# The third slot of VectorE: the adapter's first normalisation behind the second attention's row maximum and the output copy

## The chip, the cores and the metric

The kernel runs on one core of a Trainium2 chip, as one launch. The metric is device time in microseconds; lower is better. The profiled execution is a run of its own, with its own time.

## The reference

The input x holds 8 entries of 128 tokens by 128 features, f32. Two blocks follow one another, each added to x:

```python
x = x + attn(cond(x, type_idx))              # cond: relu experts, 3 shared + 2 picked, gated; attn: 16 heads of 64
x = x + ffn(cond2(x, language_ids))          # both per entry
# cond2, the adapter
h = relu(x @ W1[lang] + b1[lang]);  x = x + (h @ W2[lang] + b2[lang])
x = (x - mean) * rsqrt(var + 1e-5) * gamma[lang] + beta[lang]
# ffn
x = x + causal_attention(layernorm(x, ln1_w))   # 16 heads of 8
x = x + moe(layernorm(x, ln2_w))                # top 2 of 8 experts, gelu
```

All weights are inputs. The output has the shape of x.

## The kernel before, in words

Each engine runs an instruction stream of its own, written out by hand; semaphores tie the streams together, and an engine that waits holds back all that stands behind in its stream. The entries go through a software pipeline. After a first part (shared and picked experts) come 14 steps, and in a step the engines work on several entries at once: entry `pn` (step + 1) is projected to q, k and v of the first attention, `n1` (step) has its scores, `c1` (step - 1) its values and output, `a` (step - 2) goes through the adapter and the q, k, v of the second attention, `n2` (step - 4) and `c2` (step - 5) have the scores and values of the second attention, and `r` (step - 6) goes to the router. From step 8 on the MoE's units (`moe`, lines 738 and 720 on PE, 1154 on DVE) are put in between. Counting starts at 0, so the fifth step of the text is step 4.

A step has four slots, g = 0 to 3, one for each group of four heads, and a tail. PE (TensorE) does in a slot, in this order: the transposes of c1's probabilities (line 597), the scores of n1 (585), a quarter of pn's projection (569), the values of c1's group g - 1 (612), then the same for the second attention: transposes (597), scores of n2 (`score2`, 662 and 665), values (677). The tail has the rest of the values and of the projection (572), the transpose of the adapter's y (643), and the output product of c1 (621).

DVE (VectorE) has, by slot, the row maximum of n1 (`rowmax(0, ...)`, line 1075) and the reciprocals of the sums (`inverse`, 1081), in slots 2 and 3 the copies of k out of PSUM (`evac_k`, 1091, which PE's next projection waits for), the row maximum and reciprocals of n2 (`rowmax(1, ...)`), and in slot 2 the copy of the first half of c1's values (`evac_o(c1, 0)`, 1099, which the values of the third group on PE wait for). The adapter lies across the slots: slot 1 has the sum and its variance (1211, 1102 to 1104), slot 2 the first normalisation (1107, 1189, 1190) and the variance of its result, slot 3 the second one (1107, 1217). `link` makes DVE wait for its own instruction. In the tail stands the copy of the second half (`evac_o(c1, 1)`, 1099), which line 621 waits for.

ACT (ScalarE) takes the exponentials (`exponentials`, line 880, four instructions a group and a read of the sum behind each), each group behind its row maximum, and the copies of transposed probabilities (889). POOL (GpSimd) multiplies a group's 128x512 probabilities by their reciprocals (`normalise`, 412) as soon as `inverse` is done, first attention and then second in each slot, and raises the variances to the power -1/2 (417), for the first normalisation behind slot 0's and for the second behind slot 1's normalise.

```python
if n2 is not None:
    rowmax(1, n2, g)
    if g:
        inverse(1, n2, g - 1)
```

Of the kernel before, what the change touches and what calls it, by code (L numbers as in the profile page):

```python
# [16 lines left out]
ALU = mybir.AluOpType  # L17
# [13 lines left out]
def build_program(nc, x, itype, ilang, exp_wi, exp_wo, sh_wi, sh_wo, gate_vecs, gate_w1, gate_w2,  # L31
# [15 lines left out]
    with ExitStack() as ctx:  # L47
        def sb(name, shape, dt=F32):
            return ctx.enter_context(nc.sbuf_tensor(name, shape, dt))

        def sem(name):
            return ctx.enter_context(nc.semaphore(name))
# [21 lines left out]
        agam = [sb(f"agam{i}", [P, D]) for i in range(2)]  # L74
        abet = [sb(f"abet{i}", [P, D]) for i in range(2)]
# [58 lines left out]
        x3, xn, xg, yn, y_s, u2, zn, z_s = (eT[:, i] for i in range(B))  # L134
        u_all, acc, zT = sT[:, 0], sT[:, 1], sT[:, 2]
# [52 lines left out]
        var_done, rstd_done, y_done, yT_done = sem("var_done"), sem("rstd_done"), sem("y_done"), sem("yT_done")  # L188
        u_done, qk_done, v_done, split_done = sem("u_done"), sem("qk_done"), sem("v_done"), sem("split_done")
# [48 lines left out]
        def at_step(s):  # L238
            return [e if 0 <= e < B else None for e in (s + 1, s, s - 1, s - 2, s - 4, s - 5, s - 6)]
# [725 lines left out]
        def _(dve):  # L965
            v = nc.vector
            steps = [0]

            def link(ins):
                steps[0] += 1  # L970
                ins.then_inc(dve_chain, 1)
                dve.wait_ge(dve_chain, steps[0])
# [72 lines left out]
            def relus(k):  # L1045
                for n in range(first_use[k], first_use[k] + uses[k]):
                    if n % 2:
                        relu(n)
# [46 lines left out]
            def evac_o(b, half):  # L1095
                dve.wait_ge(pv_done[0], NG * b + 2 * half + 2)
                if b:
                    dve.wait_ge(wo_done, b)
                v.tensor_copy(oT1[:, 4 * half:4 * half + 4, :], b_out1[:, :]).then_inc(oT_done, 1)  # L1099

            def variance(k, src, done):
                link(v.bn_stats(stat[:, k, :], src))
                link(v.bn_aggr(mv[:, k, :], stat[:, k, :]))
                v.tensor_scalar(veps[:, k:k + 1], mv[:, k, 1:2], EPS, None, ALU.add).then_inc(done, 1)

            def standardise(k, dst, src):
                link(v.tensor_scalar(dst, src, mv[:, k, 0:1], rstd[:, k:k + 1], ALU.subtract, ALU.mult))
# [63 lines left out]
            for step in range(n_steps):  # L1171
                pn, n1, c1, a, n2, c2, r = at_step(step)
                if step == 2:
                    gate_products(1)
                for g in range(NG):
                    slot = NG * step + g
                    if n1 is not None:
                        rowmax(0, n1, g)
                        if g:
                            inverse(0, n1, g - 1)  # L1180
                    if a is not None and g == 0:
                        dve.wait_ge(f1_mm, 5 * a + 1)
                        v.tensor_copy(x2T[:, :], b_adapt[:, 0:P]).then_inc(x2T_done, 1)
                    if pn is not None and g >= 2:
                        evac_k(pn, g - 2)
                    if a is not None and g == 2:
                        dve.wait_ge(rstd_done, 2 * a + 1)
                        standardise(0, xn[:, :], x3[:, :])
                        link(v.tensor_tensor(xg[:, :], xn[:, :], agam[a % 2][:, :], ALU.mult))
                        v.tensor_tensor(u_all[:, a, :], xg[:, :], abet[a % 2][:, :], ALU.add).then_inc(u_done, 1)  # L1190
                        dve.wait_ge(u_done, a + 1)
                        variance(1, u_all[:, a, :], var_done)
                    if slot in up_in_slot:
                        relus(up_in_slot[slot])
                    if slot in down_in_slot:
                        job_out(down_in_slot[slot])
                    if step == 2 and g == 0:
                        gate_max(1)
                        gate_norm(1)
# [4 lines that stand above are left out]
                    if slot in combine_in_slot:  # L1204
                        combine(combine_in_slot[slot])
                    if c1 is not None and g == 2:
                        evac_o(c1, 0)
                    if a is not None and g == 1:
                        dve.wait_ge(f1_mm, 5 * a + 3)
                        dve.wait_ge(x2b_done, a + 1)  # L1210
                        link(v.tensor_tensor(x3[:, :], b_adapt[:, 256:384], x2b[:, :], ALU.add))
                        variance(0, x3[:, :], var_done)
                    if a is not None and g == 3:
                        dve.wait_ge(rstd_done, 2 * a + 2)
                        standardise(1, yn[:, :], u_all[:, a, :])
                        dve.wait_ge(ld_ffn, 80)
                        v.tensor_tensor(y_s[:, :], yn[:, :], ln1_bc[:, :], ALU.mult).then_inc(y_done, 1)
                    if r is not None and g == 1:
                        dve.wait_ge(rstdz_done, r + 1)
                        standardise(2, zn[:, :], u2[:, :])  # L1220
                        v.tensor_tensor(z_s[:, :], zn[:, :], ln2_bc[:, :], ALU.mult).then_inc(z_done, 1)
                    if g == 0 and step in weights_at:
                        router_weights(weights_at[step])
                    moe_adds(step, g)
                if n1 is not None:
                    inverse(0, n1, NG - 1)
                if c1 is not None:
                    evac_o(c1, 1)
                if n2 is not None:
                    inverse(1, n2, NG - 1)  # L1230
                if c2 is not None:
                    dve.wait_ge(pv_done[1], NG * (c2 + 1))
                    v.tensor_copy(oT2[:, :], b_out2[:, 0:P]).then_inc(oT2_done, 1)
                if a is not None:
                    dve.wait_ge(f1_mm, 5 * a + 4)
                    v.tensor_copy(yT[:, :], b_adapt[:, 384:512]).then_inc(yT_done, 1)
                if c1 is not None:
                    dve.wait_ge(wo_done, c1 + 1)
                    dve.wait_ge(xbo_done, 1)
                    v.tensor_tensor(x2[:, c1, :], b_out1[:, 0:D], xbo[:, c1, :], ALU.add).then_inc(x2_done, 1)  # L1240
                moe_adds(step, "a")
                if r is not None:
                    dve.wait_ge(zT_psum, r + 1)
                    v.tensor_copy(zT[:, r, :], b_out2[:, 256:384]).then_inc(zT_done, 1)
                if a is not None:
                    dve.wait_ge(f1_mm, 5 * a + 5)
                    if a >= 2:
                        dve.wait_ge(split_done, 2 * (a - 1))
                    v.tensor_copy(qk2[a % 2][:, :, :], b_adapt[:, 0:2 * P]).then_inc(qk_done, 1)
                    if a >= 4:  # L1250
                        dve.wait_ge(pv_done[1], NG * (a - 3))
                    dve.wait_ge(pad_done, 6)
                    v.tensor_copy(v2_heads(v2[a % 4]),
                                  b_adapt[:, 2 * P:3 * P].rearrange("p (j g d) -> p g j d", j=HG, g=NG)).then_inc(v_done, 1)
                moe_adds(step, "b")
                if r is not None and r % GM == GM - 1:
                    router_shift(r // GM)
                moe_adds(step, "c")
                if c2 is not None:
                    dve.wait_ge(out2_psum, c2 + 1)  # L1260
                    if c2:
                        dve.wait_ge(acc_init, c2)
                    v.tensor_tensor(u2[:, :], b_out2[:, 128:256], u_all[:, c2, :], ALU.add).then_inc(u2_done, 1)
                    dve.wait_ge(u2_done, c2 + 1)
                    variance(2, u2[:, :], varz_done)
                if r is not None and r % GM == GM - 1:
                    router_picks(r // GM)
                moe_adds(step, "d")
# [29 lines left out]
```

## Time and profile before

| what | us |
|---|---|
| median of 3 runs | 368.93 (365.77 to 368.98) |
| profiled execution | 369.58 |
| its span in the trace | 367.6 |
| PE busy | 333.4 |
| DVE busy | 203.5 |
| ACT busy | 197.9 |
| POOL busy | 116.6 |

The profiled execution takes 1.98 us more than its span: what lies around the first and last instruction. Busy times are sums over the span, so they tell which engine has most work, not which wait ends a stage. The timeline has a row for an instruction, or for a run of equal ones, with its start, the time from its start to its end, and the idle time before it with what ended it. A row that starts where the one before ends shows no bracket. A start plus its time may lie a little past the next start, since records overlap.

### The profile page before, as it was taken

To read this page: it belongs to the slowest core of one execution; us is meant where nothing else is said; L and a number is where in the kernel's file an instruction comes from. 1 tells how busy PE (TensorE), PEld (TensorE's weight loads), DVE (VectorE), ACT (ScalarE), POOL (GpSimd) and SP (SyncE) were. 2 spreads that over 40 slices of the span, in tenths; PEclk is the share of its full clock that TensorE was granted. 3 is DMA by queue.
4 is the path that set the end of the run, shared out by engine and by line. 5 is a ranking of instruction groups with operands and counts; after the bars stand their busy time and mean duration, and the time that the engine had idled before them with its cause. 6 is when DMAs were issued, how large, how long until landed. Compare 5 with 4: busy or idle time off the path is not lost.

```text
span 367.6 us, 7268 instructions
## 1 busy us (share of the span) xinstructions
PE 333.4 (91%) x2372; PEld 257.2 (70%) x2388; DVE 203.5 (55%) x606; ACT 197.9 (54%) x697; POOL 116.6 (32%) x171
## 2 busy tenths in 40 slices
PE   6999999999999789798898999979998889989896
PEld 5457856567797667576676876658677677767786
DVE  1522243625244875849559487676755885653643
ACT  1221123254554626467497576884748587956241
POOL 2050200012112224445645546664235443320100
PEclk9899999999999999999999999998999999989989
DMA  4995560510015012213041130411302241000000
GB/s 130 314 335 163 176 179 1 153 57 0 2 17 213 0 28 80 56 49 69 17 110 28 44 70 21 110 27 44 66 0 70 42 92 32 1 16 0 18 0 16
DMA packets 47658, 26.12 MB, mean 71 GB/s; under 512 B 22789, under 2 KB 44165, under 8 KB 47493
## 3 DMA queue, kind: packets, MB, share of 16 engines
q1 hardware_dynamic: 47188, 25.58, 25.8%
q8 instruction: 20, 0.33, 0.4%
q14 instruction: 18, 0.14, 0.1%
q10 hardware_dynamic: 432, 0.08, 0.1%
HBM read 21.97 MB, written 3.67 MB: 70 GB/s over the span
## 4 chain that ended last, share of the span: by engine, by line
PE 66%; DVE 14%; ACT 10%; issue 7%; DMA 2%; SPq 0%; DVEq 0%; ACTq 0%
PE bank L720 7%; PE bank L585 7%; PE bank L489 6%; PE bank L569 6%; PE bank L507 6%; PE bank L597 5%; PE bank L738 5%; PE bank L621 5%; PE bank L519 4%; PE bank L493 4%; PE bank L572 3%; ACT prob L880 3%; DVE negmax L1075 3%; DVE k L1091 2%; PE bank L612 2%
## 5 line engine op out<-in xcount | busy, mean ns | idle before, releaser
L1075 DVE TENSOR_REDUCE negmax<-bank 128x4 f32<-128x512 f32 x64 | 44.1, 689 | 39.8 <-PE bank L585 24.2
L412 POOL TENSOR_TENSOR prob<-prob,rinv 128x512 f32<-128x512 f32 x32 | 33.3, 1042 | 93.3 <-DVE rinv L1081 93.2
L880 ACT ACTIVATE prob<-bank,negmax 128x128 f32<-128x128 f32 x128 | 45.0, 364 | 25.5 <-DVE negmax L1075 25.5
L889 ACT ACTIVATE probT<-bank 128x512 f32<-128x512 f32 x64 | 37.8, 594 | 4.4 <-PE bank L597 4.2
L585 PE MATMUL bank<-k,q 128*128 128x256 f32 x128 | 34.1, 388 | 2.9 <-ACT prob L880 2.8
L738 PE MATMUL bank<-hid_all,xTw 128*128 128x128 f32 x256 | 35.8, 285 | 0.4 <-ACT xTw L908 0.4
L908 ACT ACTIVATE xTw<-bank 128x512 f32<-128x512 f32 x32 | 18.9, 597 | 31.8 <-PE bank L720 27.7
L738 PEld LDWEIGHTS bank<-hid_all,xTw 128*128 128x128 f32 x256 | 32.5, 195 | 4.6 <-issue 3.5
L720 PE MATMUL bank<-sT,hid_all 128*128 128x256 f32 x128 | 34.8, 410 | 0.3 <-ACT xTw L908 0.3
L989 DVE TENSOR_SCALAR hid_all<-bank 128x512 f32<-128x512 f32 x20 | 13.7, 691 | 32.8 <-PE bank L489 18.7
L1154 DVE SCALAR_TENSOR_TENSOR sT<-bank,wtok,sT 128x128 f32<-128x128 f32 x64 | 19.4, 345 | 19.2 <-PE bank L738 19.2
L585 PEld LDWEIGHTS bank<-k,q 128*128 128x128 f32 x128 | 22.0, 190 | 8.2 <-ACT prob L880 5.0
L720 PEld LDWEIGHTS bank<-sT,hid_all 128*128 128x128 f32 x128 | 23.9, 202 | 4.5 <-ACT xTw L908 1.5
L880 ACT ACTIVATE ew<-bank,negmax 128x128 f32<-128x128 f32 x64 | 22.7, 373 | 7.0 <-DVE negmax L1075 6.9
L412 POOL TENSOR_TENSOR ew<-ew,rinv 128x512 f32<-128x512 f32 x16 | 16.7, 1044 | 29.6 <-DVE rinv L1081 29.6
L880 ACT ACTIVATION_READ_ACCUMULATOR prob<-bank,negmax 128x1 f32 x128 | 26.0, 203 | 0.0
L880 ACT ACTIVATE sw<-bank,negmax 128x128 f32<-128x128 f32 x64 | 22.7, 378 | 5.1 <-DVE negmax L1075 5.1
L489 PE MATMUL bank<-xT,sw 128*128 128x512 f32 x48 | 24.0, 644 | 0.8 <-ACT hid_all L833 0.7
L902 ACT ACTIVATE v<-bank 128x512 f32<-128x512 f32 x16 | 9.6, 598 | 26.4 <-PE bank L572 26.4
L412 POOL TENSOR_TENSOR sw<-sw,rinv 128x512 f32<-128x512 f32 x16 | 16.7, 1043 | 22.0 <-DVE rinv L1081 21.9
L612 PE MATMUL bank<-probT,v 128*64 128x128 f32 x256 | 20.4, 284 | 3.5 <-DVE oT L1099 3.4
L1091 DVE COPY k<-bank 64x512 f32<-64x512 f32 x32 | 21.9, 684 | 2.6 <-PE bank L569 1.4
(151 smaller groups left out, 665.1 us busy)
## 6 DMA issues: line engine op xcount, KB each, us to landing
ew<-in_L_cond_expert_wi SPq DMA_DIRECT2D x8, 512.0 KB, 4.0
ew<-in_L_cond_expert_wo SPq DMA_DIRECT2D x8, 512.0 KB, 5.3
k_dram<-pieces SPq DMA_DIRECT2D x24, 96.0 KB, 1.7
ew<-q_dram SPq DMA_DIRECT2D x24, 96.0 KB
ew<-k_dram SPq DMA_DIRECT2D x24, 96.0 KB
hid_all<-in_L_ffn_w SPq DMA_DIRECT2D x1, 1024.0 KB, 4.9
sw<-in_L_cond_share_wi SPq DMA_DIRECT2D x3, 256.0 KB, 4.8
sw<-in_L_cond_share_wo SPq DMA_DIRECT2D x3, 256.0 KB, 5.7
```

What stands on the lines that cost most here:

```text
L412: g.tensor_tensor(part, part, rinv[t][b % 2][:, heads].unsqueeze(2).broadcast_to([P, HG, P]), ALU.mult).then_inc(norm_done[t], 1)
L489: last = mm(hidden_bank(n)[:, :], swi[:, i, j * P:(j + 1) * P], xT[:, grp * GB:(grp + 1) * GB, :], start=True, stop=True)
L507: last = mm(shared_bank(si)[:, :], swo[:, i, c, :], hid[n % 8][:, :], start=(c == 0), stop=(c == FC - 1))
L569: last = mm(b_proj[:, c * P:(c + 1) * P], w[:, ch * P:(ch + 1) * P], cT[:, b, :], start=True, stop=True)
L585: last = mm(b_score[0][:, c * 256:(c + 1) * 256], q1[b % 2][:, ch, :], k1[b % 2][:, ch, :, :], start=True, stop=True)
L612: last = mm(b_out1[odd * DH1:(odd + 1) * DH1, (ch % 4) * P:(ch % 4 + 1) * P], v1[b % 2][:, head * DH1:(head + 1) * DH1], probT[0][m % 2][: ...
L720: last = mm(hidden_moe(n)[:, c * GM * P:(c + 1) * GM * P], mw1[:, (e * MC + c) * P:(e * MC + c + 1) * P], zT[:, g * GM:(g + 1) * GM, :], s ...
L738: last = mm(moe_bank(k)[:, bb * P:(bb + 1) * P], hM[k % 4][:, (c * GM + bb) * P:(c * GM + bb + 1) * P], mw2[:, e * MC + c, :], start=(c == ...
L880: last = a_(prob[t][b % 2][:, head, :], shown, ACT.Exp, bias=negmax[t][b % 2][:, head:head + 1], accum_out=rowsum[t][b % 2][:, head:head + 1])
L889: a_(probT[t][m % 2][:, :, :], b_probT[t][:, :], ACT.Copy).then_inc(pT_done[t], 1)
L1075: v.tensor_reduce(negmax[t][b % 2][:, g * HG:(g + 1) * HG], shown[:, :].rearrange("p (h k) -> p h k", h=HG), AX.X, ALU.max, negate=True).t ...
L1091: last = v.tensor_copy(k1[b % 2][rows, 4 * half:4 * half + 4, odd, :], b_proj[rows, :].rearrange("p (c k) -> p c k", c=4))
```

## The change

The adapter's first normalisation with its variance, six DVE instructions, is taken from behind `evac_k` of slot 2 and put behind `evac_o(c1, 0)`. With it go its wait for `rstd_done` and its signals `u_done` and `var_done`. No other engine's stream is changed. It runs in the eight steps from 2 to 9. In steps 2 and 3 there is no n2, and in step 9 no c1, so there only one of the two is passed.

```diff
                     if pn is not None and g >= 2:
                         evac_k(pn, g - 2)
-                    if a is not None and g == 2:
-                        dve.wait_ge(rstd_done, 2 * a + 1)
-                        standardise(0, xn[:, :], x3[:, :])
-                        link(v.tensor_tensor(xg[:, :], xn[:, :], agam[a % 2][:, :], ALU.mult))
-                        v.tensor_tensor(u_all[:, a, :], xg[:, :], abet[a % 2][:, :], ALU.add).then_inc(u_done, 1)
-                        dve.wait_ge(u_done, a + 1)
-                        variance(1, u_all[:, a, :], var_done)
                     if slot in up_in_slot:
                         relus(up_in_slot[slot])
...
                     if c1 is not None and g == 2:
                         evac_o(c1, 0)
+                    if a is not None and g == 2:
+                        dve.wait_ge(rstd_done, 2 * a + 1)
+                        standardise(0, xn[:, :], x3[:, :])
+                        link(v.tensor_tensor(xg[:, :], xn[:, :], agam[a % 2][:, :], ALU.mult))
+                        v.tensor_tensor(u_all[:, a, :], xg[:, :], abet[a % 2][:, :], ALU.add).then_inc(u_done, 1)
+                        dve.wait_ge(u_done, a + 1)
+                        variance(1, u_all[:, a, :], var_done)
```

DVE in step 4, slot 2 and the start of slot 3, before. `negmax1` and `rinv1` belong to the second attention, `negmax0` and `rinv0` to the first; `k1` is evac_k, `oT1` evac_o, `agam0` and `abet0` are gamma and beta, `bank2` to `bank6` are PSUM.

```order
L1091 COPY k1_1<-bank0 64x4x128 x2
L1107 TENSOR_SCALAR eT<-eT,mv,rstd 128x128
L1189 TENSOR_TENSOR eT<-eT,agam0 128x128
L1190 TENSOR_TENSOR sT<-eT,abet0 128x128
L1102 BN_STATS stat<-sT 128x6
L1103 BN_AGGR mv<-stat 128x2
L1104 TENSOR_SCALAR veps<-mv 128x1
L1075 TENSOR_REDUCE negmax1_0<-bank3 128x4
L1081 RECIPROCAL rinv1_0<-rowsum1_0 128x4
L1099 COPY oT1<-bank6 128x512
L1075 TENSOR_REDUCE negmax0_0<-bank2 128x4
L1081 RECIPROCAL rinv0_0<-rowsum0_0 128x4
```

The same place with the change:

```order
L1091 COPY k1_1<-bank0 64x4x128 x2
L1075 TENSOR_REDUCE negmax1_0<-bank3 128x4
L1081 RECIPROCAL rinv1_0<-rowsum1_0 128x4
L1099 COPY oT1<-bank6 128x512
L1107 TENSOR_SCALAR eT<-eT,mv,rstd 128x128
L1204 TENSOR_TENSOR eT<-eT,agam0 128x128
L1205 TENSOR_TENSOR sT<-eT,abet0 128x128
L1102 BN_STATS stat<-sT 128x6
L1103 BN_AGGR mv<-stat 128x2
L1104 TENSOR_SCALAR veps<-mv 128x1
L1075 TENSOR_REDUCE negmax0_0<-bank2 128x4
L1081 RECIPROCAL rinv0_0<-rowsum0_0 128x4
```

The three rows negmax1, rinv1 and oT1 stand directly behind the copy of k, and the six of the adapter behind them, just ahead of the first attention's next row maximum; slot 3's rows stay where they were.

DVE in step 9, slots 1 to 3, before. `sT<-bank0,wtok,sT` is the MoE's sum (line 1154).

```order
L1154 SCALAR_TENSOR_TENSOR sT<-bank0,wtok,sT 128x128 x2
L1107 TENSOR_SCALAR eT<-eT,mv,rstd 128x128
L1189 TENSOR_TENSOR eT<-eT,agam1 128x128
L1190 TENSOR_TENSOR sT<-eT,abet1 128x128
L1102 BN_STATS stat<-sT 128x6
L1103 BN_AGGR mv<-stat 128x2
L1104 TENSOR_SCALAR veps<-mv 128x1
L1075 TENSOR_REDUCE negmax1_1<-bank2 128x4
L1081 RECIPROCAL rinv1_1<-rowsum1_1 128x4
L1154 SCALAR_TENSOR_TENSOR sT<-bank0,wtok,sT 128x128 x2
L1075 TENSOR_REDUCE negmax1_1<-bank3 128x4
```

The same place with the change:

```order
L1154 SCALAR_TENSOR_TENSOR sT<-bank0,wtok,sT 128x128 x2
L1075 TENSOR_REDUCE negmax1_1<-bank2 128x4
L1081 RECIPROCAL rinv1_1<-rowsum1_1 128x4
L1107 TENSOR_SCALAR eT<-eT,mv,rstd 128x128
L1204 TENSOR_TENSOR eT<-eT,agam1 128x128
L1205 TENSOR_TENSOR sT<-eT,abet1 128x128
L1102 BN_STATS stat<-sT 128x6
L1103 BN_AGGR mv<-stat 128x2
L1104 TENSOR_SCALAR veps<-mv 128x1
L1154 SCALAR_TENSOR_TENSOR sT<-bank0,wtok,sT 128x128 x2
L1075 TENSOR_REDUCE negmax1_1<-bank3 128x4
```

Here only negmax1 and rinv1 pass the six rows; the MoE's sum still stands behind all eight.

## Rows read from the trace of the kernel before

**Rows 1.** The page's chain that ended last, shares by engine.
```profile
PE 66%; DVE 14%; ACT 10%; issue 7%; DMA 2%; SPq 0%; DVEq 0%; ACTq 0%
```
**Rows 2.** Timeline of DVE, fifth step: start us, us, engine, line, operation, [idle before <-releaser].
```profile
168.21 1.39 DVE L1091 COPY k<-bank 64x512 f32<-64x512 f32 x2 [0.17 <-issue]
...
169.64 0.35 DVE L1107 TENSOR_SCALAR eT<-eT,mv,rstd 128x128 f32<-128x128 f32 x1
...
171.40 0.69 DVE L1075 TENSOR_REDUCE negmax<-bank 128x4 f32<-128x512 f32 x1
...
172.09 0.66 DVE L1099 COPY oT<-bank 128x512 f32<-128x512 f32 x1
...
172.67 0.68 DVE L1075 TENSOR_REDUCE negmax<-bank 128x4 f32<-128x512 f32 x1
...
175.35 0.17 DVE L1081 RECIPROCAL rinv<-rowsum 128x4 f32<-128x4 f32 x1
...
175.78 1.01 DVE L1217 TENSOR_TENSOR eT<-eT,ln_bc 128x128 f32<-128x128 f32 x1
...
176.80 0.65 DVE L1099 COPY oT<-bank 128x512 f32<-128x512 f32 x1
```
**Rows 3.** Timeline of PE, fifth step.
```profile
168.87 0.39 PE L665 MATMUL bank<-ew 72*128 72x128 bf16 x4 [0.16 <-issue]
...
172.80 0.66 PE L612 MATMUL bank<-probT,v 128*64 128x128 f32 x8 [0.99 <-DVE oT L1099]
...
177.60 2.02 PE L621 MATMUL bank<-wo_s,oT 128*128 128x128 f32 x16 [0.42 <-DVE oT L1099]
```
**Rows 4.** Timeline of POOL, fifth step.
```profile
172.25 1.04 POOL L412 TENSOR_TENSOR ew<-ew,rinv 128x512 f32<-128x512 f32 x1 [3.09 <-DVE rinv L1081]
...
175.59 1.05 POOL L412 TENSOR_TENSOR ew<-ew,rinv 128x512 f32<-128x512 f32 x1 [0.78 <-DVE rinv L1081]
```
**Rows 5.** Timeline, tenth step: line 1107 on DVE beside line 412.
```profile
289.61 1.21 DVE L1107 TENSOR_SCALAR eT<-sT,mv,rstd 128x128 f32<-128x128 f32 x1
```
**Rows 6.** Timeline of POOL, tenth step.
```profile
289.69 1.04 POOL L412 TENSOR_TENSOR sw<-sw,rinv 128x512 f32<-128x512 f32 x1
```
**Rows 7.** Timeline of PE, sixth step.
```profile
192.97 0.39 PE L665 MATMUL bank<-ew 72*128 72x128 bf16 x4
...
201.23 2.02 PE L621 MATMUL bank<-wo_s,oT 128*128 128x128 f32 x16
```
**Rows 8.** Timeline of DVE, sixth step, copy of the second half.
```profile
200.43 0.65 DVE L1099 COPY oT<-bank 128x512 f32<-128x512 f32 x1
```
**Rows 9.** Timeline of DVE, ninth step, start of the six instructions.
```profile
263.24 0.34 DVE L1107 TENSOR_SCALAR eT<-eT,mv,rstd 128x128 f32<-128x128 f32 x1
```
**Rows 10.** Timeline of DVE, eighth step.
```profile
238.38 0.32 DVE L1107 TENSOR_SCALAR eT<-eT,mv,rstd 128x128 f32<-128x128 f32 x1
...
238.73 1.01 DVE L1189 TENSOR_TENSOR eT<-eT,agam 128x128 f32<-128x128 f32 x1
...
243.84 0.69 DVE L1075 TENSOR_REDUCE negmax<-bank 128x4 f32<-128x512 f32 x1 [1.10 <-PE bank L665]
```
**Rows 11.** Timeline of PE, eighth step.
```profile
238.87 0.39 PE L665 MATMUL bank<-ew 72*128 72x128 bf16 x4
...
246.70 3.49 PE L621 MATMUL bank<-wo_s,oT 128*128 128x128 f32 x16 [0.43 <-DVE oT L1099]
```
**Rows 12.** Timeline of PE, ninth and tenth steps.
```profile
263.91 0.39 PE L665 MATMUL bank<-ew 72*128 72x128 bf16 x4
...
285.39 0.39 PE L665 MATMUL bank<-ew 72*128 72x128 bf16 x4
...
292.07 0.30 PE L693 MATMUL bank<-ident,eT 128*128 128x128 f32 x1 [0.55 <-DVE oT L1233]
```
**Rows 13.** Timeline of DVE, ninth step, last row maximum.
```profile
268.00 0.69 DVE L1075 TENSOR_REDUCE negmax<-bank 128x4 f32<-128x512 f32 x1 [1.26 <-PE bank L665]
```
**Rows 14.** Windows view: PE, PEld, DVE, ACT, POOL busy; granted clock, DMA, GB/s.
```profile
246.00:249.00 3.00, 2.57 (x13) 2.41 (x14) 1.11 (x4) 1.99 (x6) 2.04 (x2) 0.66 0.05 13
```

## The prediction

> **What bounds the kernel now.** I read the page's chain first: 66% of the span is PE, 14% DVE, 10% ACT [rows 1]. So the kernel is bound by PE for most of a step and is handed to other engines in stretches. The chain in order of time shows which: from slot 2 of a step to its tail it changes from PE to row maxima, exponentials and copies. So I read the timelines of all engines there, once for each step that the change touches (2 to 9).
>
> In step 4, DVE works without a gap from the copy of k at 168.21 to the end of the second half's copy at 176.80 + 0.65 = 177.45 [rows 2], and PE's output product starts at 177.60, 0.15 behind it, after 0.42 idle [rows 3]. Whatever order DVE has inside this stretch, the product starts 0.15 us behind its last instruction. Step 5 ends in the same way although no idle time is shown: the copy ends at 200.43 + 0.65 = 201.08 [rows 8] and the product starts at 201.23 [rows 7], again 0.15 later. So in these steps the length of DVE's stretch sets the end, and earlier row maxima alone give nothing.
>
> **What the change gives to the engines that wait.** The six instructions take 171.40 - 169.64 = 1.76 us [rows 2]. In step 4 the second attention's scores are ready at 168.87 + 0.39 = 169.26 [rows 3], so its row maximum can start at 169.64 instead of 171.40: its exponentials come 1.76 us earlier, and its multiplication on POOL too. The copy of the first half comes 1.76 us earlier as well, and PE's values at 172.80, which waited 0.99 for it [rows 3], can start about 1 us earlier. But the first attention's next row maximum, at 172.67 [rows 2], stays where it is: as many instructions stand ahead of it as before. The copy of k, the last row maximum, the second normalisation and the copy for the output product stand behind that. PE's 0.99 therefore becomes idle time further on. ACT is no way round it: the first attention's last exponentials stand behind that row maximum, and the product waits for DVE anyway. The gain in steps 2 to 6 is thus 0. In steps 2 and 3 only the output copy moves, POOL has no work that meets the six instructions, and their effect is 0 both ways.
>
> **What the change costs: DVE and POOL exclude each other.** Line 1217, a two-input operation that takes 0.29 us elsewhere, takes 1.01 us in step 4 [rows 2]: it starts at 175.78, while POOL multiplies from 175.59 to 176.64 [rows 4], and ends 0.15 us behind POOL. POOL's multiplication starts 0.24 us behind the reciprocal (175.35 to 175.59) [rows 2, 4]. Line 1107 itself is held in step 9: 1.21 us [rows 5] instead of 0.32 to 0.35 [rows 2, 10], ending at 290.82, 0.09 behind POOL's end at 289.69 + 1.04 = 290.73 [rows 6]. The Trainium skill (SBUF — State Buffer, Who interferes with whom) says the same: the pair of ports that the two engines share is an exclusive lock, and tensor_scalar and two-input operations can want it, while tensor_reduce never does. By that rule the operation of line 1107 is held as a whole; if only the two-input ones were, line 1189 would be held for its last 0.1 us (to 171.68 in place of 171.58 in the working that follows), each of steps 4 to 8 would cost 0.10 and not 0.36, and the sum would be near 0.1. The trace agrees with the rule in [rows 5].
>
> Before, POOL is idle for 3.09 us up to 172.25, waiting for the reciprocal [rows 4]; the six instructions run in just this hole. With the change the reciprocal goes ahead of them. Step 4: row maximum 169.64, reciprocal 0.61 later at 170.25 (as a row maximum with its reciprocal take before the next start), POOL from 170.49 to 171.53. The copy starts 0.69 behind the row maximum (171.40 to 172.09), at 170.33, and line 1107 0.58 later (172.09 to 172.67), at 170.91 [rows 2]. Unhindered it would end at 171.26; held, at 171.53 + 0.09 = 171.62. Cost: 0.36 us, on DVE's closed stretch. The other five meet no POOL work.
>
> Terms by step, each read against what ends the step:
> - Step 4: +0.36.
> - Step 5: the scores of the second attention are ready only at 192.97 + 0.39 = 193.36 [rows 7]; the row maximum would start at 193.39 where the six started at 193.26, so DVE waits 0.13. With 0.36: +0.49.
> - Step 6: the same pattern with a wait of 0.10: +0.46.
> - Step 7: no k is copied here, and line 1189 is now held (1.01 us) by POOL's multiplication for the first attention [rows 10]. DVE would wait for the scores until 238.87 + 0.39 = 239.26 [rows 11], 0.91 us after 238.38 where line 1107 starts now; the 0.72 of line 1189 goes, 0.36 comes, and the net delay up to the next row maximum is some 0.6. But the last row maximum idles 1.10 us for PE [rows 10], whose scores come earlier now that they wait neither for the output copy nor for late exponentials. It starts at about 243.26 instead of 243.84. Two of POOL's multiplications then stand back to back from 243.41 to 245.45, line 1217 ends 0.15 behind, and the product starts 0.75 later at 246.35 instead of 246.70 [rows 11]: -0.35.
> - Step 8: DVE waits for scores from 263.24, where line 1107 starts now [rows 9], to 263.91 + 0.39 = 264.30 [rows 12], 1.09 us with the signal, plus 0.36. Against that stands the idle time of 1.26 before the last row maximum [rows 13]; what is left is +0.13 (the row starts overlap a little less).
> - Step 9: the row maximum starts at 285.39 + 0.39 + 0.03 = 285.81 [rows 12], POOL at 286.66. Line 1107 starts at 286.50, ahead of POOL, and the two-input line behind it is held by 0.72. The MoE's sum comes 1 us late, and PE's next unit with it, but line 1107's wait of 0.9 in slot 3 [rows 5] partly goes. The transpose of z at 292.07 [rows 12] comes +0.26.
>
> Sum: 0.36 + 0.49 + 0.46 - 0.35 + 0.13 + 0.26 = **+1.35 us**. Against the profiled execution's 369.58 (span 367.6 and 1.98 around it) that is 370.93. That execution was 0.65 above the median of 368.93; by the median the changed kernel takes 368.93 + 1.35 = 370.28, or 0.37% more. The unknown is how long a hold lasts: its ends are 0 (POOL is done when line 1107 comes) and 0.89 a step (1.21 - 0.32, [rows 5, 10]). I take 0.36 because start times, not a typical value, give it. Over the five steps 4 to 8 the ends make the sum -0.4 to +4.0.
>
> **Delays elsewhere.** POOL's power for the second normalisation waits for the six instructions, now 2.1 us later. Behind it stands the multiplication for the first attention's third group, needed by PE only a step later; and the second normalisation comes at 175.4, so 2 us are left. In steps 2 to 8 nothing else waits for `u_done` soon; the adapter's loads are two entries ahead.
>
> **The rivals.**
> A: the earlier row maximum reaches the end of the step, and the kernel gains. For it: PE's values waited 0.99 us for the copy [rows 3]. Against it: [rows 2, 3] show DVE closed. If the 1.76 came through in the five steps 4 to 8 it would be 8.8 us, 360.1. More likely a part comes through: with no hold, and the product as early as PE itself could be, a step gains the 0.42 us that PE is idle before it [rows 3], five of them 2.1: 366.8.
> B: the hold is there but is hidden, since PE or ACT end the steps after all, and DVE's last copy has room. Then the terms of steps 4 to 6 fall to 0 and steps 7 to 9 cancel: 368.9.
> C, the other side, and worse than my case: POOL wins the pair in each touched step for its whole multiplication. The point from which it decides is a reciprocal that comes within 0.2 us of line 1107 in place of 0.66 ahead, as happens if DVE finds the output copy already behind it or waits for scores. Each step 4 to 8 then loses 0.89 in place of 0.36, 2.6 more: 372.9.
> D: PE's clock. At 246 to 249 us the granted clock has a mean of 0.66, that is 1.2 GHz for most of the stretch [rows 14], and the output product takes 3.49 instead of 2.02 us [rows 3, 11], 1.47 more. The product's start moves against the clock's changes in every step, so one such stretch may come or go: 368.8 or 371.8. Ahead of the slow product PE was idle for 0.43 us [rows 11]; in step 4 it was idle for 0.99 and 0.42 and the product ran at full clock, in 2.02 us [rows 3], so I see no trend.
>
> **How the numbers follow.** My case, the hold with about +1.35: 0.50. B: 0.16. A: 0.12, of which 0.03 for a large gain. C: 0.10. D on top of it: 0.12, half each way. About 1% (3.7 us) is what a measurement of this kernel can tell from no change. Faster by over that takes the large gain or a part of A with a clock stretch less: 0.06. Slower by over that takes 372.6, so C, or my case with a clock stretch more: 0.13. The rest, 0.81, is within 1%. The range reaches down to A's part, with a little below it, 366.6, and up to C, 372.9.
>
> **What would show it.** Right: in steps 4 to 6 line 1107 of the first normalisation takes about 0.7 us and ends 0.1 behind a multiplication of POOL; exponentials of the second attention's third group start 1.6 to 1.8 us earlier within the step; PE no longer waits in slot 3 for the output copy, but as long later on for k or the output product; DVE's time from the copy of k to the last output copy grows by about 0.4. Wrong: line 1107 at 0.35, or PE's output product starting earlier in the step although DVE's stretch is no shorter.

## The result, and the profile after

The changed kernel takes 371.42 us (median of 21 executions, 368.33 to 373.44), the kernel before in the same comparison 367.28 (363.87 to 369.47). The ratio is 1.0115, 95% interval 1.0092 to 1.0139: slower by 1.15%, or 4.2 us. Forecast were 370.3 us and +1.35, and within 1% of the kernel before as the likeliest outcome with 0.81; slower by over 1% had 0.13. The size of the loss is three times the one forecast. That the time lies in the range given is luck: the kernel before took 1.65 us less in this comparison than the 368.93 us from which the forecast starts. From 368.93 a loss of 1.15% leads to 373.2 us, above the range's end of 372.9. The ratios here and below leave out the few executions that took over 1.5% more than the fastest of their kernel; the times at 1.2 GHz are over all executions.

The profiled execution of the changed kernel took 371.49 us, its span 369.5. Its chain by engine, against [rows 1]:

```profile
PE 68%; DVE 16%; issue 7%; ACT 6%; DMA 1%; SPq 0%; DVEq 0%; ACTq 0%
```

ACT's share fell from 10 to 6%: the exponentials did leave the chain, in steps 5 and 6 among others. The shares of PE and DVE each grew by two points. DVE in step 4, against [rows 2] (start, us, engine, line, operation, [idle before]):

```profile
167.63 1.39 DVE L1091 COPY k<-bank 64x512 f32<-64x512 f32 x2 [0.17 <-issue]
169.05 0.69 DVE L1075 TENSOR_REDUCE negmax<-bank 128x4 f32<-128x512 f32 x1
169.66 0.17 DVE L1081 RECIPROCAL rinv<-rowsum 128x4 f32<-128x4 f32 x1
169.74 0.66 DVE L1099 COPY oT<-bank 128x512 f32<-128x512 f32 x1
170.32 0.71 DVE L1107 TENSOR_SCALAR eT<-eT,mv,rstd 128x128 f32<-128x128 f32 x1
171.06 0.29 DVE L1204 TENSOR_TENSOR eT<-eT,agam 128x128 f32<-128x128 f32 x1
...
172.26 0.15 DVE L1104 TENSOR_SCALAR veps<-mv 128x1 f32<-128x1 f32 x1
172.33 0.68 DVE L1075 TENSOR_REDUCE negmax<-bank 128x4 f32<-128x512 f32 x1
...
175.45 1.01 DVE L1217 TENSOR_TENSOR eT<-eT,ln_bc 128x128 f32<-128x128 f32 x1
...
176.47 0.65 DVE L1099 COPY oT<-bank 128x512 f32<-128x512 f32 x1
```

POOL there, against [rows 4]:

```profile
169.90 1.04 POOL L412 TENSOR_TENSOR ew<-ew,rinv 128x512 f32<-128x512 f32 x1 [1.33 <-DVE rinv L1081]
172.49 0.55 POOL L417 TENSOR_TENSOR rstd<-veps,minus_half 128x1 f32<-128x1 f32 x1 [1.54 <-DVE veps L1104]
```

POOL multiplies from 169.90 to 170.94, 0.24 behind the reciprocal at 169.66. Line 1107 starts at 170.32 and ends at 171.03, 0.09 behind POOL: 0.71 us where it took 0.35. DVE's stretch from the copy of k to the end of the last output copy is 177.12 - 167.63 = 9.49 us, where it was 9.24.

PE in step 4, against [rows 3]:

```profile
171.17 0.66 PE L612 MATMUL bank<-probT,v 128*64 128x128 f32 x8
...
174.52 1.10 PE L572 MATMUL bank<-wv_s,cT 128*128 128x512 f32 x2 [1.56 <-DVE k L1091]
176.51 0.33 PE L643 MATMUL bank<-ident,eT 128*128 128x128 f32 x1 [0.90 <-DVE eT L1217]
177.27 3.55 PE L621 MATMUL bank<-wo_s,oT 128*128 128x128 f32 x16 [0.43 <-DVE oT L1099]
```

The same place in the kernel before has two waits that [rows 3] leave out:

```profile
173.69 0.39 PE L662 MATMUL bank<-causal,ident_bf 128*128 128x512 bf16 x1 [0.22 <-ACT ew L880]
...
176.85 0.33 PE L643 MATMUL bank<-ident,eT 128*128 128x128 f32 x1 [0.87 <-DVE eT L1217]
```

With the change the values at 171.17 wait for nothing. The idle time has gone to the projection at 174.52, where it is 1.56 us, and two more waits of 0.90 and 0.43 follow. The output product then takes 3.55 us where it took 2.02, and the windows say why (us of PE, PEld, DVE, ACT, POOL busy; then the granted clock as a share of 2.4 GHz, DMA share, GB/s):

```profile
174.00:177.00 3.00, 1.42 (x3) 0.43 (x3) 2.94 (x7) 2.42 (x13) 1.64 (x3) 1.00 0.11 31
177.00:180.00 3.00, 2.73 (x13) 2.77 (x14) 0.38 (x3) 0.12 (x1) 1.66 (x2) 0.51 0.12 35
```

PE is busy for 1.42 of 3 us up to 177, at full clock, and gets 1.2 GHz for nearly all of the next 3. In the profiled execution before, step 4 ran at full clock, and only step 7's product was slow [rows 11, 14]. Now those of steps 3, 4 and 7 are. Over all executions the time can be summed: since the clock is either 1.2 or 2.4 GHz, PE with a mean granted clock c over a span s had 1.2 GHz for 2(1 - c)s. That is 17.0 us on average after (21 executions) and 9.8 before (79 executions, those beside the experiments below; for the 21 beside the change the clock is not on record). The expectations below count this time in stretches, of which the changed kernel's profile has five and the one before four; the mean before is three to one digit.

To tell data flow (what the order and the waits cost at full clock) from the clock, I take the starts of PE's output product (line 621) in consecutive steps, and for each interval an execution without a slow product. A column is the interval from the product of one step to the next.

| kernel | 3 to 4 | 4 to 5 | 5 to 6 | 6 to 7 | 7 to 8 |
|---|---|---|---|---|---|
| before, full clock | 22.61 | 23.63 | 23.85 | 21.62 | 23.05 |
| change, full clock | 22.84 | 24.01 | 24.24 | 21.32 | 23.19 |
| difference | +0.23 | +0.38 | +0.39 | -0.30 | +0.14 |
| forecast | +0.36 | +0.49 | +0.46 | -0.35 | +0.13 |
| change as profiled | 24.49 | 25.53 | 24.23 | 21.34 | 24.75 |

(The second row is from the kernel with the move from step 4 on; the value 23.05 is from the kernel before with filling products, both below.) From step 8's product to the transpose of z in step 9 the change has 294.15 - 273.12 = 21.03 us where it was 292.07 - 271.32 = 20.75: +0.28, forecast +0.26. The six terms of the forecast thus come to 1.12 us, of 1.35. Steps 2 and 3, forecast at 0, gained a little: from the product of step 1 to that of step 2, and on to that of step 3, it is 21.68 and 20.12 us where it was 21.81 and 20.25, -0.13 each. The whole data flow costs 1.12 - 0.26 = 0.86 us. The slow products add 1.65, 1.52 and 1.56 us to their intervals.

### The profile page after: what moved, and what is told of

Same layout as the page of the kernel before. It is cut to its first block, busy times and chain, and to the rows that moved or that the text cites. A ratio compares the mean times of both kernels' runs of the same rounds, so it can differ in the third digit from the quotient of the medians.

```text
span 369.5 us, 7268 instructions
## 1 busy us (share of the span) xinstructions
PE 335.3 (91%) x2372; PEld 260.2 (70%) x2388; DVE 204.5 (55%) x606; ACT 198.6 (54%) x697; POOL 116.9 (32%) x171
## 4 chain that ended last, share of the span: by engine, by line
PE 68%; DVE 16%; issue 7%; ACT 6%; DMA 1%; SPq 0%; DVEq 0%; ACTq 0%
PE bank L720 8%; PE bank L585 6%; PE bank L597 6%; PE bank L738 6%; PE bank L507 6%; PE bank L569 6%; PE bank L621 5%; PE bank L489 5%; PE bank L519 4%; PE bank L493 4%; DVE negmax L1075 3%; PE bank L572 3%; DVE oT L1099 2%; DVE k L1091 2%; PE bank L612 2%
## 5 line engine op out<-in xcount | busy, mean ns | idle before, releaser
L417 POOL TENSOR_TENSOR rstd<-veps,minus_half 128x1 f32<-128x1 f32 x24 | 13.3, 553 | 41.6 <-DVE veps L1104 41.6
L621 PE MATMUL bank<-wo_s,oT 128*128 128x128 f32 x128 | 20.5, 327 | 3.0 <-DVE oT L1099 3.0
L489 PE MATMUL bank<-xT,sw 128*128 128x512 f32 x48 | 22.3, 606 | 0.8 <-ACT hid_all L833 0.7
```

The lines of the kernel that those rows point to most:

```text
L489: last = mm(hidden_bank(n)[:, :], swi[:, i, j * P:(j + 1) * P], xT[:, grp * GB:(grp + 1) * GB, :], start=True, stop=True)
L621: last = mm(b_out1[:, 0:D], oT1[:, c, :], wo_s[:, c, :], start=(c == 0), stop=(c == NCH - 1))
```

## The experiments

All ratios are to the kernel before, run beside them on the same chip, with 95% intervals. "At 1.2 GHz" is the mean 2(1 - c)s over a kernel's executions. Its standard error is 0.3 us for the kernel before, 0.8 for the change, 1.8 for the move from step 4 on, and 0.4 to 1.2 for the others. The hold is POOL's hold of line 1107.

| kernel | ratio | at 1.2 GHz, us |
|---|---|---|
| the change | 1.0115 (1.0092 to 1.0139) | 17.0 |
| the move in steps 2 and 3 alone | 1.0005 (0.9974 to 1.0036) | 8.8 |
| the move from step 4 on | 1.0076 (1.0042 to 1.0111) | 16.2 |
| the move in step 4 alone | 0.9999 (0.9969 to 1.0029) | 12.1 |
| the move from step 5 on | 0.9997 (0.9972 to 1.0021) | 10.3 |
| the change, slot 2's reciprocal behind | 1.0048 (1.0017 to 1.0078) | 12.6 |
| the change, PE filled in steps 2 to 4 | 1.0027 (1.0001 to 1.0053) | 9.7 |
| the change, PE filled in step 4 | 1.0013 (0.9988 to 1.0038) | 9.7 |
| the change, PE filled in steps 2 and 3 | 1.0097 (1.0062 to 1.0132) | 16.0 |
| before, PE filled in steps 2 and 3 | 0.9999 (0.9975 to 1.0024) | 10.6 |
| before, slot 3's reciprocal behind | 0.9879 (0.9846 to 0.9911) | 6.0 |
| the same, and slot 2's row maximum ahead | 0.9844 (0.9815 to 0.9873) | 5.1 |
| the change, both reciprocals behind | 0.9809 (0.9775 to 0.9844) | 4.6 |

**The move in a part of the steps.** The same lines, at both places, with a condition on the step:

```diff
-                    if a is not None and g == 2:
+                    if a is not None and g == 2 and step > 3:    # early place: steps 4 on as before
...
+                    if a is not None and g == 2 and step <= 3:   # late place: steps 2 and 3
```

> The kernel before, with the six instructions behind the output copy in steps 2 and 3 alone, as in the change; from step 4 on as before. In these two steps no second attention runs and line 1107 met no work of POOL in the changed kernel's trace. Theory H (hold alone, 0.36 us a step from step 4): ratio to the kernel before 1.000. Theory K (clock: the idle time of PE in slot 3 is gathered into one stretch of 1.3 to 1.5 us ahead of the copy of k, and PE then falls to 1.2 GHz more often, 1.4 us each time): about one slow stretch more, ratio 1.003 to 1.005, with the output product of step 2 or 3 at 3.4 us instead of 2.0 in some executions.

1.0005, and no more time at 1.2 GHz than before. Theory K is wrong for these steps: PE's idle time ahead of the projection is gathered (1.27 and 1.47 us in the changed kernel) and costs nothing that this measurement can tell. That the changed kernel's profile has a slow product in step 3 is one execution, and not what makes the kernel slower.

> The kernel before, with the six instructions moved from step 4 on alone; steps 2 and 3 as before. Theory H: as the change, its whole data flow, +1.3 us by my sum (ratio 1.0035), and nothing less than the change. Theory K: +1.3 us and the slow stretch that step 4 adds, 1.4: ratio 1.006 to 1.008, between the kernel before and the change.

1.0076, with 16.2 us at 1.2 GHz: the change's slow time within the error, without steps 2 and 3. Its one profiled execution had no slow product up to step 8, and gives the data flow of the table above.

> The change in step 4 alone, all other steps as before. Theory K with step 4 as the place (the fill in step 4 alone brought the change back from five slow stretches to three): nearly the whole loss comes with this one step, one and a half to two slow stretches more than before at 1.4 us and 0.25 of data flow, ratio 1.006 to 1.009, mean granted clock 0.98. If the loss is spread over the steps in proportion to the hold: ratio 1.001.

> The change from step 5 on, step 4 as before. Theory K with step 4 as the place: no slow stretch more than before, only the hold's data flow, 0.38 + 0.39 - 0.30 + 0.14 = 0.6 us, ratio 1.001 to 1.003. If every step's hold brings slow stretches: ratio 1.007 or more.

0.9999 and 0.9997. The first goes against what I expected: step 4 alone brings 12.1 us at 1.2 GHz, 2.3 more than before, and not the 6 to 7 of all steps from 4 on. In its profile the slow product is there, in step 4, behind the same wait of 1.56 us:

```profile
173.25 1.92 PE L572 MATMUL bank<-wv_s,cT 128*128 128x512 f32 x2 [1.56 <-DVE k L1091]
...
176.00 3.75 PE L621 MATMUL bank<-wo_s,oT 128*128 128x128 f32 x16 [0.28 <-DVE oT L1099]
```

Here the clock fell before the three waits were over: the projection behind the first of them already takes 1.92 us in place of 1.10. Steps from 5 on bring 0.5 us, and their ratio lies a little below the 1.001 to 1.003 expected. The two parts together, the move from step 4 on, bring 6.4. As slow time the difference from 2.3 + 0.5 is within twice its error (3.6 with 2.3); as time, 0.9999 and 0.9997 do not add up to 1.0076. See what stays open below.

**POOL's hold taken away.** The reciprocal of slot 2, which releases POOL's multiplication, goes behind the six instructions:

```diff
                     if n2 is not None:
                         rowmax(1, n2, g)
-                        if g:
+                        if g and g != 2:
                             inverse(1, n2, g - 1)
...
                         variance(1, u_all[:, a, :], var_done)
+                    if n2 is not None and g == 2:
+                        inverse(1, n2, 1)
```

> The change, with the second attention's reciprocal of slot 2 behind the six instructions, so that POOL's multiplication starts only when they are done. Line 1107 should take 0.35 us instead of 0.71. Theory H: the cost of the hold, 0.36 in each of steps 4 to 8 and 0.7 in step 9, goes: 1.5 to 2.0 us less than the change, ratio to the kernel before 1.006 if the clock's share stays, 1.000 if there is none. Theory K: PE's gathered idle time is still 1.2 us or more in steps 2 to 4, so two slow stretches stay: ratio 1.006 to 1.008.

1.0048. DVE in step 4:

```profile
168.25 0.68 DVE L1099 COPY oT<-bank 128x512 f32<-128x512 f32 x1
168.85 0.34 DVE L1107 TENSOR_SCALAR eT<-eT,mv,rstd 128x128 f32<-128x128 f32 x1
169.22 0.29 DVE L1204 TENSOR_TENSOR eT<-eT,agam 128x128 f32<-128x128 f32 x1
```

Line 1107 is back at 0.34 us. The intervals from product to product are 22.48, 23.65, 23.87 and 21.82 for the first four columns, so that steps 4 to 7 stand at -0.13, +0.02, +0.02 and +0.20 against the kernel before. The change has 0.36 more in step 4 and 0.36 and 0.37 more in steps 5 and 6: that is the hold. The kernel is still 1.8 us slower than the one before. The clock, at 12.6 us of 1.2 GHz, accounts for about 1.1 of it by the fit given further below (2.8 x 0.40), with a wide error; the wait ahead of the projection of step 4 is 1.19 us here.

**PE's idle time filled.** Products of the unit matrix into a part of a bank that nobody reads then; the output stays as it is:

```diff
+                if a is not None and step <= 4:      # or step == 4, or step <= 3
+                    for _ in range(10):              # 7 in the kernel before
+                        mm(b_adapt[:, 384:512], ident[:, :], ident[:, :], start=True, stop=True)
                 if pn is not None:
                     project(pn, 4)
```

> The change, with ten 128x128 products of the unit matrix on PE in steps 2 to 4, ahead of the projection that waits for the copy of k; they write a part of a PSUM bank that nothing reads before it is written again. They fill about 1.1 us of the 1.3 to 1.6 that PE is idle there and change no other engine. Theory K: the slow stretches of steps 3 and 4 go, 1.4 us each: mean granted clock from 0.977 to 0.985 or more, ratio to the kernel before 1.002 to 1.005. Theory H: nothing changes or it costs up to 0.3 us: ratio 1.011.

1.0027, with 9.7 us at 1.2 GHz. This is as theory K has it, and H allows no such gain. From step 4 on its data flow is the change's (22.78, 24.02, 24.24, 21.33, 23.19 us). In steps 2 and 3 the filling lasts longer than the wait and delays the product: 22.13 and 20.30 us up to the products of steps 2 and 3, where the change has 21.68 and 20.12, so 0.45 and 0.18 us are the filling's own cost. The next three say which idle time it is:

> The change, with the ten filling products ahead of the projection in step 4 alone. The first runs showed that steps 2 and 3 alone cost nothing, so theory K now puts the extra slow stretches on step 4's 1.6 us of idle time, and on what follows it: one stretch or more fewer than the change's 5.0 by the granted clock, ratio about 1.005. If instead the idle time of steps 2 and 3 matters only together with step 4 (theory S, a sum over steps), one to two stretches fewer here and in the kernel that fills 2 and 3. If slow stretches depend on neither: ratio 1.011.

> The change, with the filling products in steps 2 and 3 alone. Theory K with step 4 as the place: the same slow stretches as the change, about 5 by the granted clock, ratio 1.009 to 1.012. Theory S: one stretch fewer, ratio 1.006.

> The kernel before, with seven filling products in steps 2 and 3, where PE is idle for 0.95 us ahead of the projection. A control for the filling itself. If filling only undoes what the change did to the clock: ratio 1.000, three slow stretches. If filling helps any version: one stretch fewer, ratio 0.996.

Filling step 4 alone gives 1.0013 and 9.7 us at 1.2 GHz, as in the kernel before. Filling steps 2 and 3 gives 1.0097 and 16.0, as the change. The control gives 0.9999 and 10.6. In step 4 the ten products, 20 records of the trace, take 2.50 us and not the 1.1 that I had expected. So they fill the whole wait of 1.56 us and delay the projection by about 0.7, at no cost to the step: PE's wait for line 1217 is 0.27 us in place of 0.90, for the copy 0.42, and the product is at full clock:

```profile
172.81 2.50 PE L794 MATMUL bank<-ident 128*128 128x128 f32 x20
175.14 1.02 PE L572 MATMUL bank<-wv_s,cT 128*128 128x512 f32 x2
176.44 0.33 PE L643 MATMUL bank<-ident,eT 128*128 128x128 f32 x1 [0.27 <-DVE eT L1220]
177.19 2.02 PE L621 MATMUL bank<-wo_s,oT 128*128 128x128 f32 x16 [0.42 <-DVE oT L1102]
```

So the change's extra slow time needs PE's idle time in step 4: filling it takes about 3.7 us off the change, from 1.0115 to 1.0013 (the two intervals do not meet). It is not enough by itself, as the move in step 4 alone showed. And 7.3 us less at 1.2 GHz is about two of the change's five stretches, of which step 4's own product can be one: some of what the filling took off lies in other steps.

**The hold that was there before, taken away.** Slot 3 has the same pattern in the kernel before: a reciprocal, and line 1217 held by POOL [rows 2, 4].

```diff
-                        if g:
+                        if g and g != 3:
                             inverse(1, n2, g - 1)
...
                         v.tensor_tensor(y_s[:, :], yn[:, :], ln1_bc[:, :], ALU.mult).then_inc(y_done, 1)
+                    if n2 is not None and g == 3:
+                        inverse(1, n2, 2)
```

> The kernel before, with the second attention's reciprocal of slot 3 behind the second normalisation (line 1217), so that POOL's multiplication no longer holds line 1217 for 0.7 us. Theory H, the exclusion of DVE and POOL on DVE's closed stretch: 0.72 us less in steps 4 and 7, some 0.3 in step 9, nothing in steps 5 and 6, where PE itself is ready only then: 1.7 us less, ratio 0.995, line 1217 at 0.29 us. If the hold of line 1217 lies beside other work: ratio 1.000.

0.9879, more than I expected. DVE in step 4:

```profile
173.81 0.34 DVE L1107 TENSOR_SCALAR eT<-sT,mv,rstd 128x128 f32<-128x128 f32 x1
174.19 0.29 DVE L1217 TENSOR_TENSOR eT<-eT,ln_bc 128x128 f32<-128x128 f32 x1
174.40 0.23 DVE L1081 RECIPROCAL rinv<-rowsum 128x4 f32<-128x4 f32 x2
174.55 0.66 DVE L1099 COPY oT<-bank 128x512 f32<-128x512 f32 x1
```

Line 1217 takes 0.29 us. The intervals are 21.89, 23.61, 23.74, 20.82 and 22.61: -0.72, -0.02, -0.11, -0.80 and -0.44 against the kernel before. Steps 4 to 7 are as worked out; step 8 I had counted at nothing. Up to the transpose of z in step 9 another 0.25 goes (286.63 - 266.13 = 20.50), so the data flow gives 2.34 us of the 4.4 measured. Of the rest about 1.5 is the clock, at 6.0 us of 1.2 GHz in place of 9.8, which I had not expected.

Two versions build on this. One is the kernel before with both this and slot 2's row maximum, alone, ahead of the six; the other is the change with both reciprocals behind:

```diff
+                    if n2 is not None and g == 2:
+                        rowmax(1, n2, g)
                     if a is not None and g == 2:
                         dve.wait_ge(rstd_done, 2 * a + 1)
```

```diff
-                        if g:
+                        if g and g < 2:
                             inverse(1, n2, g - 1)
...
+                    if n2 is not None and g == 2:
+                        inverse(1, n2, 1)
...
+                    if n2 is not None and g == 3:
+                        inverse(1, n2, 2)
```

> The kernel before, with slot 3's reciprocal of the second attention behind line 1217, and slot 2's row maximum alone ahead of the six instructions; its reciprocal and the output copy stay behind them. The exponentials of the third group start 1.7 us earlier, POOL holds nothing, PE's idle time is not gathered. In steps 5 and 6 ACT's chain ends 0.5 us earlier, so 0.3 to 0.5 us a step beyond the version with the reciprocal alone: ratio 0.985 to 0.987. If the row maximum gives nothing even then: 0.988.

> The change, with the second attention's reciprocals of slots 2 and 3 behind the adapter's normalisations of the same slots, so that POOL holds neither. Theory H: 1.5 to 2 us less than the version with slot 2's alone, which stood at 1.0048, so ratio 1.000. If the clock gains as in the kernel before with slot 3's reciprocal behind (0.988, of which slow stretches were one fewer): 0.990 to 0.996. Against that kernel it should be slower, since PE's idle time in step 4 is still gathered.

0.9844 and 0.9809. Here the earlier row maximum does pay: both have 22.99 us from the product of step 4 to that of step 5 (before 23.63) and 23.15 or 23.14 in the next (before 23.85). ACT in step 5 of the second kernel, at the first attention's last exponentials and the copy behind them, which PE's values at 196.57 wait for:

```profile
194.43 0.37 ACT L880 ACTIVATE prob<-bank,negmax 128x128 f32<-128x128 f32 x1 [0.90 <-DVE negmax L1075]
...
195.82 0.61 ACT L889 ACTIVATE probT<-bank 128x512 f32<-128x512 f32 x1
```

PE in the same place:

```profile
196.57 0.43 PE L677 MATMUL bank<-probT,v 128*32 128x128 f32 x8 [0.54 <-ACT probT L889]
196.93 1.12 PE L572 MATMUL bank<-wv_s,cT 128*128 128x512 f32 x2
197.89 0.27 PE L643 MATMUL bank<-ident,eT 128*128 128x128 f32 x1
198.00 1.96 PE L621 MATMUL bank<-wo_s,oT 128*128 128x128 f32 x16
```

With no hold in either slot, step 5's product starts straight behind PE's own transpose, with no wait for DVE. The row maximum alone loses again in step 8. It waits 1.01 us for the scores there, and the six instructions and the output copy wait behind it, so that PE's values wait 1.21 us for the copy. The interval from 7 to 8 is 23.72, against 22.74 with the copy ahead and 22.61 with neither moved:

```profile
259.35 0.69 DVE L1075 TENSOR_REDUCE negmax<-bank 128x4 f32<-128x512 f32 x1 [1.01 <-PE bank L665]
...
262.40 0.66 PE L612 MATMUL bank<-probT,v 128*64 128x128 f32 x8 [1.21 <-DVE oT L1099]
```

I had expected the change's order to be the slower one of the two, since its idle time in step 4 is gathered (1.19 us). It is the faster one, with 4.6 us at 1.2 GHz, the same as 5.1 within the error; the difference is about what steps 2, 3 and 8 give as data flow (0.12, 0.11 and 0.98 us). The gathered wait of 1.19 us thus brought no slow time here. The change's own order with both reciprocals behind is thus the best version that was run: 361.43 us, 0.9809 of the kernel before.

## Why the prediction was right or wrong, point by point

*DVE's stretch sets the end of steps 4 to 6, and what comes earlier inside it gives nothing.* Right in step 4, and in steps 5 and 6 of the changed kernel. Line 612 no longer waits, and the idle time is found at the projection. For steps 5 and 6 of the kernel before, the reason given was wrong. The copy did end 0.15 us ahead of step 5's product [rows 7, 8], but PE was not waiting for it. It had waited for ACT, and had worked since (the first three lines are before, the last is the change):

```profile
199.78 0.43 PE L677 MATMUL bank<-probT,v 128*32 128x128 f32 x8 [0.71 <-ACT probT L889]
200.13 1.13 PE L572 MATMUL bank<-wv_s,cT 128*128 128x512 f32 x2
201.09 0.27 PE L643 MATMUL bank<-ident,eT 128*128 128x128 f32 x1
...
202.80 2.02 PE L621 MATMUL bank<-wo_s,oT 128*128 128x128 f32 x16 [0.43 <-DVE oT L1099]
```

The chain that ended last goes through ACT's exponentials there, and DVE's stretch was level with it. With line 1217's hold gone DVE has 0.72 us less in slot 3, and steps 5 and 6 become only 0.02 and 0.11 shorter. So what DVE gains there gives nothing, while what it loses counts in full, and the forecast's terms for these steps came out for a reason that it did not have.

*POOL's multiplication moves onto line 1107 and holds it to 0.09 us behind its end, 0.36 us a step.* Right: 0.70 to 0.71 us in each of steps 4 to 8, and the kernel with the reciprocal behind shows it by taking it away. The two-input line behind it is held in step 9, as forecast:

```profile
288.31 0.32 DVE L1107 TENSOR_SCALAR eT<-eT,mv,rstd 128x128 f32<-128x128 f32 x1
288.66 1.01 DVE L1204 TENSOR_TENSOR eT<-eT,agam 128x128 f32<-128x128 f32 x1
```

The Trainium skill (SBUF — State Buffer, Who interferes with whom) describes the pair of ports as an exclusive lock that tensor_scalar can want too. The trace agrees: 0.70 to 0.71 us in five steps for an operation with one tensor input, which [rows 5] had shown only once. How long the hold lasts came from the 0.09 of [rows 5, 6]; the five ended 0.07 to 0.09 us behind POOL.

*The terms of steps 4, 5 and 6 were +0.36, +0.49 and +0.46.* Measured +0.23, +0.38 and +0.39. From the start of the six instructions to the row maximum behind them it was 171.40 - 169.64 = 1.76 us [rows 2]; now it is 172.33 - 170.32 = 2.01, or 1.65 without the hold's 0.36. The row maximum behind them comes 0.11 sooner, and I had taken the stretch as a sum of the same gaps. The terms of steps 7, 8 and 9 were -0.35, +0.13 and +0.26; they came out at -0.30, +0.14 and +0.28.

*"PE's 0.99 therefore becomes idle time further on", priced at nothing.* This is the step that failed. As data flow the sentence is right: the wait comes back at the projection, and the step ends no later for it. As time it is not: the sum has no term for what the moved idle time does to the clock. The idle time moves from the values, in the middle of slot 3, to the projection, next to two other waits: 1.56, 0.90 and 0.43 us within 4.3 us, where there had been 0.99, 0.22, 0.87 and 0.42 within 5.8. The kernel has 7.2 us more at 1.2 GHz. By the fit over the changed kernel's 21 executions, 0.40 us of time for 1 us at 1.2 GHz, that is 2.9 us, which with 0.86 of data flow makes 3.8 of the 4.2 measured. The filling of step 4 shows that this time needs the idle time there. Whether its place or its length counts, the runs do not settle: with the hold its sum grew too, from 2.50 to 2.89 us. With slot 2's reciprocal behind, the sum is as before (1.19 + 0.90 + 0.43 = 2.52) and only gathered, and the kernel has 2.8 us more at 1.2 GHz, with an error of 1.2.

*Rival D: one such stretch may come or go; "so I see no trend".* The mechanism was named, with 1.47 us for one. The trend was missed, since I read the clock as chance. The prediction compared only the waits of one step with those of another in the kernel before, and of those it left out 0.22 and 0.87 us in step 4 and 0.77 and 0.71 in step 7. It did not compare step 4 before with step 4 with the change, which could be worked out from the same timelines. Rival C, DVE held longer, gave nearly the right time (+4.0) by a wrong mechanism. Rival A was right in one part: the exponentials can pay, but only where POOL's hold on line 1217 is gone.

**What stays open.** Why the move in step 4 alone and from step 5 on cost nothing measurable, but both together 1.0076; why gathered waits in steps 2 and 3 cost nothing, and the gathered 1.19 us of step 4 cost nothing once line 1217 was no longer held; and why the kernels with less DVE time in slot 3 have less slow time. Step 7 changes too: PE's 0.77 and 0.71 us have become one wait of 1.53 for ACT, and its part was not tried alone. Times of later waits move with those of earlier steps, and this may decide which of them meet a fall of the clock; the runs did not separate this, and only one profile of each kernel shows where its slow stretches lie.

## What to carry to other kernels

Ask two things of an instruction that is moved ahead: which engine its signal sets going, and whether that engine shares a port with what now runs in its place; and where the idle time of TensorE goes, even if its sum hardly changes. A wait that vanishes and comes back longer beside other waits can cost more than it did before, through the clock. Here it helped to put the two reciprocals of 0.17 us that release POOL behind the lines that POOL had then held up by 0.36 and 0.72 us: the changed kernel, 1.15% slower than the start, became 1.9% faster than it. Part of that came through the clock, for a reason that stays open.

## What the runs showed of the hardware

- An operation of VectorE with one tensor input in SBUF (line 1107) waits for GpSimd's multiplication like one with two: it ended 0.07 to 0.09 us behind it in five steps (0.70 to 0.71 us in place of 0.35), the two-input lines 0.15 behind (1.01 in place of 0.29).
- TensorE's granted clock fell to 1.2 GHz behind 1.56, 0.90 and 0.43 us of waits in 4.3 us, and a product of 2.02 us took 3.55. Ten unit products, 2.50 us of work without use, placed into the first wait, kept the mean time at 1.2 GHz at 9.7 us in place of 17.0, and made the changed kernel 1% faster.
- The fall is not certain: with the change from step 4 on, one execution had the same waits (1.57, 0.90 and 0.43 us) and its product took 2.02 us; with the move in step 4 alone the mean time at 1.2 GHz was 12.1 us, against 9.8 before.
